# Weaving both borders of an attention stage into the tiles of the FFN stages beside it

### Which function is being tuned?

```python
x = x + 0.5 * ffn(layernorm(x))
x = x + attn(layernorm(x))          # 16 heads of 8, causal, window of 32 keys
x = x + 0.5 * ffn(layernorm(x))

def ffn(x):
    top = argmax(x @ gate_w.T + gate_b + expert_bias)
    for e in range(8):
        y_e = relu(x @ w1[e] + b1[e]) @ w2[e] + b2[e]     # 128 -> 512 -> 128
        out = out + (top == e) * y_e
```

### What was edited?

In the first FFN, DVE does `all_tiles` and `segment_ends` of the second table before the first tile, and `TABLE_TILE` moves from 5 to 3. At the first border POOL does its step ahead of `add_y` of the same tile, where it did it one tile later; the last three tiles use one bank of PSUM for the second half of h and one for y (`LAST_WOVEN`), which leaves two banks for turning batch 0 and projecting its q and k inside those tiles. At the second border `normalise(15)` and `step_weigh` come before the second FFN begins, the later steps sit earlier among its tiles, POOL does the last steps (whose scatters complete `sorted_x`) before `add_y` of tiles 0 and 1, and four of the eight pad stores go from SP's queue to ACT's. The block ends without GpSimd's drain.

```diff
@@ -50,7 +50,8 @@
...
 FIRST_HALF = HALF_TILES + EXPERTS - 1
-TABLE_TILE = 5
+TABLE_TILE = 3
+PAD_TILE = 7
...
@@ -383,7 +384,7 @@
...
         N_GATE, N_ATTENTION = 5, 7
-        block = ctx.enter_context(nc.Block())
+        block = ctx.enter_context(nc.Block(no_gpsimd_drain=True))
...
@@ -422,7 +423,7 @@
...
                 sp.wait_ge(pads_known, L + 1)
-                for e in range(EXPERTS):
+                for e in range(EXPERTS // 2 if L else EXPERTS):
                     row = sp.value_load(pad_row[L][0:1, e:e + 1], min_val=0, max_val=(SPARE - 1) * P)
...
@@ -538,7 +539,7 @@
...
                     mask_previous(b - 1, 1 - s)
-                if 0 <= p < BATCH // 2 and b < BATCH:
+                if 0 <= p < BATCH // 2 and b != BATCH + 1:
                     scatter_rows()
...
@@ -549,7 +550,7 @@
...
                         normalised(AN[:, o], b + 3, 4 * o).then_inc(an_ready, 1)
-                if 0 <= p < BATCH // 2 and b >= BATCH:
+                if b == BATCH + 1:
                     scatter_rows()
...
@@ -572,15 +573,15 @@
...
                 for b, at in AHEAD_STEPS:
-                    if j == at + 1:
+                    if j == at:
                         straight_step(step, b)
...
             for J in range(FTILES, 2 * FTILES):
-                if J == FTILES + 2:
+                if J == FTILES:
                     straight_step(step, BATCH + 3)
                     straight_step(step, BATCH + 4)
-                if J == FTILES + 5:
+                if J == FTILES + 1:
                     straight_step(step, BATCH + 5)
...
@@ -599,6 +600,13 @@
...
+            def store_pads(L):
+                act.wait_ge(pads_known, L + 1)
+                for e in range(EXPERTS // 2, EXPERTS):
+                    row = act.value_load(pad_row[L][0:1, e:e + 1], min_val=0, max_val=(SPARE - 1) * P)
+                    act.dma_start(xs_d[L][bass.ds(row, P), :], pads[:]).then_inc(pads_stored[L], 16)
...
@@ -648,6 +656,8 @@
...
                     j = J + 1 - first
+                    if L == 1 and j == PAD_TILE:
+                        store_pads(L)
                     if j == FIRST_TILES:
...
@@ -665,14 +675,14 @@
...
-            def qk_copy(b, s):
+            def qk_copy(b, s, bank=QK_B):
                 act.wait_ge(qk_full, b + 1)
...
                     nc.scalar.activation(QH[:, s, :, h * QB:(h + 1) * QB],
-                                         PS[:, QK_B, 0:SEQ].rearrange("p (k q) -> p k q", q=QB), ACT.Identity,
+                                         PS[:, bank, 0:SEQ].rearrange("p (k q) -> p k q", q=QB), ACT.Identity,
                                          bias=BQM[:, h:h + 1], scale=const("head_col")[:, h:h + 1])
-                nc.scalar.activation(KS[:, s, QB:KPAD], PS[:, QK_B, SEQ:2 * SEQ], ACT.Identity,
+                nc.scalar.activation(KS[:, s, QB:KPAD], PS[:, bank, SEQ:2 * SEQ], ACT.Identity,
                                      bias=BQKV[:, 1:2]).then_inc(qk_ready, 1)
...
@@ -736,18 +746,23 @@
...
             act.sem_inc(act_phase, 1)
-            ffn(0, lambda j, half: None)
+            def first_batch(j, half):
+                if (j, half) == (FTILES - 2, 0):
+                    at_copy(0, 0)
+            ffn(0, first_batch)
             act.wait_ge(w_attention, 16 * N_ATTENTION)
...
             act.wait_ge(bufs_zeroed, 1)
-            attention_schedule(step)
+            qk_copy(0, 0, O_B)
+            attention_schedule(step, -1)
             def drain(j, half):
+                if (j, half) == (0, 0):
+                    straight_step(step, BATCH)
                 if (j, half) == (1, 1):
-                    straight_step(step, BATCH)
-                if (j, half) == (3, 0):
                     straight_step(step, BATCH + 1)
-                if (j, half) == (4, 1):
+                if (j, half) == (3, 1):
                     straight_step(step, BATCH + 2)
...
@@ -1143,17 +1158,15 @@
...
             begin_ffn(0)
+            all_tiles(0)
+            segment_ends(3)
             dve.wait_ge(b2_halved, 1)
...
                 if j == 1:
-                    all_tiles(L)
+                    segment_of_tile(3)
                 if j == 2:
-                    segment_ends(3)
-                if j == 3:
-                    segment_of_tile(3)
-                if j == 4:
                     tile_table(3)
...
@@ -1169,26 +1182,26 @@
...
             attention_schedule(step, AHEAD_STEPS[-1][0] + 1)
-            straight_step(step_but_norm, BATCH)
+            straight_step(step, BATCH)
             begin_ffn(1)
             def drain(j, half):
-                if (j, half) == (0, 1):
-                    normalise(BATCH - 1)
+                if (j, half) == (1, 0):
+                    straight_step(step, BATCH + 1)
                 if (j, half) == (2, 1):
-                    straight_step(step, BATCH + 1)
-                if (j, half) == (3, 1):
                     straight_step(step, BATCH + 2)
+                if (j, half) == (4, 1):
+                    straight_step(step, BATCH + 3)
                 if (j, half) == (5, 1):
-                    straight_step(step, BATCH + 3)
-                if (j, half) == (6, 1):
                     dve.wait_ge(counted, 4)
...
                     segment_ends(3)
+                if (j, half) == (6, 0):
                     segment_of_tile(3)
+                if (j, half) == (6, 1):
                     tile_table(3)
...
@@ -1261,7 +1274,7 @@
...
                     for bank, full, half in ((HA_B[s], ha_full, 0), (h_second_bank(J, HB_B), hb_full, FC // 2)):
-                        if half and woven(J - 1) and bank == h_second_bank(J - 1, HB_B):
+                        if half and J > first and bank == h_second_bank(J - 1, HB_B):
                             pe.wait_ge(hb_ready, done(J - 1))
...
@@ -1277,7 +1290,7 @@
...
                     bank = y_bank(J, Y_B)
-                    if woven(J - 1) and bank == y_bank(J - 1, Y_B):
+                    if J > first and bank == y_bank(J - 1, Y_B):
                         pe.wait_ge(y_ready, done(J - 1))
...
@@ -1302,10 +1315,10 @@
...
-            def project_qk(b, s):
+            def project_qk(b, s, bank=QK_B):
                 pe.wait_ge(at_ready, b + 1)
-                mm(PS[:, QK_B, 0:SEQ], WQ[:], AT[:, s, :], start=True, stop=True)
-                mm(PS[:, QK_B, SEQ:2 * SEQ], WK[:], AT[:, s, :], start=True, stop=True).then_inc(qk_full, 1)
+                mm(PS[:, bank, 0:SEQ], WQ[:], AT[:, s, :], start=True, stop=True)
+                mm(PS[:, bank, SEQ:2 * SEQ], WK[:], AT[:, s, :], start=True, stop=True).then_inc(qk_full, 1)
...
@@ -1458,33 +1471,41 @@
...
             pe.wait_ge(dve_phase, 1)
-            ffn(0, lambda j, half: None)
+            def first_batch(j, half):
+                if (j, half) == (FTILES - 3, 1):
+                    pe.wait_ge(w_attention, 16 * N_ATTENTION)
+                    turn_a(0, 0)
+                if (j, half) == (FTILES - 2, 1):
+                    pe.wait_ge(y_ready, done(FTILES - LAST_WOVEN - 1))
+                    project_qk(0, 0, O_B)
+            ffn(0, first_batch)
+            pe.wait_ge(weights_turned, 1)
+            pe.wait_ge(qk_ready, 1)
+            turn_a(1, 1)
+            scores(0, 0)
+            project_qk(1, 1)
             pe.wait_ge(y_ready, done(FTILES - 1))
-            pe.wait_ge(act_phase, 2)
-            pe.wait_ge(dve_phase, 2)
-            pe.wait_ge(w_attention, 16 * N_ATTENTION)
-            pe.wait_ge(weights_turned, 1)
-            attention_schedule(step)
+            project_v(0, 0)
+            attention_schedule(step, 0)
             straight_step(step_products, BATCH)
             pe.wait_ge(s_read, BATCH)
+            straight_step(step_weigh, BATCH)
             def drain(j, half):
-                if (j, half) == (0, 1):
-                    straight_step(step_weigh, BATCH)
+                if (j, half) == (0, 0):
+                    straight_step(step_turns, BATCH)
+                if (j, half) == (1, 0):
+                    straight_step(step_products, BATCH + 1)
                 if (j, half) == (1, 1):
-                    straight_step(step_turns, BATCH)
+                    straight_step(step_turns, BATCH + 1)
                 if (j, half) == (2, 1):
-                    straight_step(step_products, BATCH + 1)
-                if (j, half) == (3, 0):
-                    straight_step(step_turns, BATCH + 1)
+                    straight_step(step_products, BATCH + 2)
                 if (j, half) == (3, 1):
-                    straight_step(step_products, BATCH + 2)
+                    straight_step(step_turns, BATCH + 2)
                 if (j, half) == (4, 1):
-                    straight_step(step_turns, BATCH + 2)
+                    straight_step(step_products, BATCH + 3)
                 if (j, half) == (5, 1):
-                    straight_step(step_products, BATCH + 3)
-                if (j, half) == (6, 1):
```

(3 more changed lines are left out.)

### Where does the old version spend its time?

One profiled execution on the slowest core, in us unless ns is written; L12 is line 12 of the kernel. 1 busy time (PEld: TensorE's weight loads), 2 busy tenths in 40 slices (PEclk: granted clock), 3 DMA queues, 4 the chain that ended last, 5 costly groups with the idle time before them and its releaser, 6 DMA issues.

```text
span 426.0 us, 16723 instructions
## 1 busy us (share of the span) xinstructions
PE 336.6 (79%) x6222; PEld 309.9 (73%) x6222; DVE 283.7 (67%) x944; ACT 249.5 (59%) x579; POOL 264.0 (62%) x300
## 2 busy tenths in 40 slices
PE   0837788899997698889888888896689509999990
PEld 0726687899997586778767777775579509999980
DVE  4735368577877258778787887698656804877860
ACT  3506145477775379777776878774136205777760
POOL 8487787355555817655588798977553762454550
PEclk9999999899999869999999999999569957999996
DMA  7996643543360120000000001100050344433200
GB/s 209 346 344 190 191 145 113 138 121 108 88 179 17 31 73 3 5 3 5 4 28 30 28 29 43 41 28 30 16 152 7 129 148 127 113 110 103 61 19 1
DMA packets 33697, 37.86 MB, mean 89 GB/s; under 512 B 5549, under 2 KB 28210, under 8 KB 33616
## 3 DMA queue, kind: packets, MB, share of 16 engines
q1 hardware_dynamic: 27184, 23.64, 19.8%
q0 software_dynamic: 5568, 12.73, 8.6%
q10 hardware_dynamic: 864, 0.42, 0.5%
HBM read 20.06 MB, written 17.63 MB: 88 GB/s over the span
## 4 chain that ended last, share of the span: by engine, by line
PE 59%; issue 10%; DVE 9%; ACT 8%; POOL 7%; DMA 3%; DVEq 1%; SPq 0%; ACTq 0%; POOLq 0%
PE PS L1207 55%; ACT QH L672 3%; POOL sorted_x L492 3%; PE PS L1256 2%; ACT OT L699 1%; POOL rstd L509 1%; PE PS L1212 1%; ACT ROWS L608 1%; POOL out_x L499 1%; DMA ROWS<-in_L_attn_x 1%; DMA xs<-sorted_x 1%; PE PS L1302 1%; DVE stats L788 1%; DMA sorted_x<-ROWS,slot 1%; DVE E L1004 1%
## 5 line engine op out<-in xcount | busy, mean ns | idle before, releaser
L1207 PE MATMUL PS<-xT,w1s 128*128 128x128 f32 x624 | 89.1, 289 | 6.9 <-DVE w1s L948 6.8
L1207 PEld LDWEIGHTS PS<-xT,w1s 128*128 128x128 f32 x624 | 81.6, 204 | 9.0 <-issue 7.3
L1207 PE MATMUL PS<-w2s,hT 128*128 128x128 f32 x624 | 85.7, 282 | 0.2
L1207 PEld LDWEIGHTS PS<-w2s,hT 128*128 128x128 f32 x624 | 78.5, 197 | 0.9 <-ACT w2s L637 0.6
L492 POOL DMA_INDIRECT sorted_x<-ROWS,slot x64 | 63.7, 995 | 22.6 <-issue 16.3
L967 DVE TENSOR_SCALAR hT<-PS,B 128x128 f32<-128x128 f32 x156 | 47.6, 347 | 40.5 <-PE PS L1207 39.2
L630 ACT ACTIVATE hT<-PS,B 128x128 f32<-128x128 f32 x156 | 49.2, 364 | 38.7 <-PE PS L1207 38.6
L499 POOL DMA_INDIRECT out_x<-xs x39 | 38.4, 985 | 37.3 <-DVE xs L984 31.2
L499 POOL DMA_INDIRECT y_by_token<-xs x39 | 38.5, 986 | 35.0 <-DVE xs L984 32.8
L528 POOL TENSOR_TENSOR PU<-PT,C 128x1024 f32<-128x1024 f32 x16 | 32.3, 2018 | 37.4 <-DVE PT L1020 37.3
L623 ACT COPY xT<-PS 128x128 f32<-128x128 f32 x78 | 20.7, 266 | 48.5 <-PE PS L1256 42.2
(11 more groups left out here) (121 smaller groups left out, 663.9 us busy)
## 6 DMA issues: line engine op xcount, KB each, us to landing
xs<-sorted_x SPq DMA_DIRECT2D x78, 130.0 KB, 2.2
sorted_x<-pads SPq DMA_DIRECT2D x16, 130.0 KB
ROWS<-in_L_attn_x SPq DMA_DIRECT2D x8, 256.0 KB, 6.8
W<-in_L_ffn_w SPq DMA_DIRECT2D x1, 2048.0 KB, 8.2
ROWS<-y_by_token SPq DMA_DIRECT2D x8, 256.0 KB, 3.9
sorted_x<-pads SPq DMA_DIRECT2D x2, 910.0 KB
sorted_x<-ROWS,slot POOLq DMA_INDIRECT x64, 2.6
y_by_token<-xs POOLq DMA_INDIRECT x39, 2.3
```

What stands on the lines that cost most here:

```text
L1207: return nc.tensor.matmul(*a, skip_group_check=True, **k)
```

### How fast was the old version?

| what | value |
|---|---|
| time, median of 3 runs | 425.25 us (424.14 to 425.30) |
| the profiled execution, its own time | 427.83 us |
| span of that execution in the trace | 426.0 us |
| PE busy | 336.6 us (79%) |
| DVE busy | 283.7 us (67%) |
| ACT busy | 249.5 us (59%) |
| POOL busy | 264.0 us (62%) |
| PE busy in 336 to 350 us, the second border | 0.43 of 14 us |
| PE busy in 140 to 148 us, the first border | 4.79 of 8 us |

### Did it help?

Change in run time: -5.8%.

The changed kernel takes 400.85 us (median of 4 runs, 399.99 to 401.75), the kernel before 425.27 us beside it; the ratio is 0.9417, with a 95% interval of 0.9366 to 0.9467. That is 24.4 us less. The profiled executions took 399.99 us after (span 398.2 us) and 427.83 us before (span 426.0 us), so the two traces differ by 27.8 us: the profiled execution of before was 2.6 us above its median.

A forecast was written before the change was run, and what follows sets the result against it. PE was taken to bound the steady FFN tiles but to wait at the borders for other engines' ordered lists. Terms 8.5 + 6 + 1.5 + 1 = 17 us, about 16 after returned waits, gave 409 us, between 401 and 418.

The forecast's parts named there:

- The drain: End of the block: dropping GpSimd's closing drain shortens the 9.3 us after the last out_x issue, perhaps by 1 us.
- The first tables: First FFN: sooner tables return about 2 us of PE idling at tile 9's load, less a ReLU delay: 1.5 us.
- The wait for the rows of tile 9: First FFN: tile 9's load at 74.44 waited for the table, PE idling about 2 us; sooner tables return it.
- The later first ReLU: Start of the first FFN: a delay taken off the gain from sooner tables, leaving 1.5 us; no size of its own.
- The first border: First FFN to attention: POOL's earlier normalisation, batch 0's work inside the last tiles and a better clock give 6 us together.
- GpSimd's steps a tile sooner: End of the first FFN: POOL's late normalisation holds DVE and so PE; moving it ahead of y gives about 2.3 us.
- Batch 0's projection and the clock: Before the first scores: projection and q copy inside the last tiles, about 2.5 us; shorter gap may return 1.5 us of half clock.
- The second border: Attention to second FFN, the largest term: row scatters ahead of y and sooner slots, less a delayed first tile, counted 8.5 us.
- The scatters can begin when the slots are there: 7.3 us less: Before the second FFN's waiting tile: with rows ahead of y, the last four row scatters need not follow out_x scatters.
- the earlier drain steps bring the slots forward by a tile, about 2.5 us: Second FFN's start: last routing slots come sooner, but weigh and normalise ahead delay the first tile by about 1.9 us.
- Halving them keeps them off the path: Second FFN's start: pad stores take 8.2 us on one queue; halving them there keeps them from delaying PE's next tile.
- Waits in the tighter woven tiles: Tiles with chains squeezed in: some of the 17 us sum returns as waits, leaving about 16 us.

### Why was the prediction too cautious?

The direction and the places were right: 409 us (401 to 418) was predicted and 400.85 us measured, just below the range. The kernel became 24.4 us faster because TensorE waits less at three places between its even stretches, and because nothing waits for a drain of GpSimd's behind its last one. Between the profiled executions, which are 27.8 us apart, the first border gave 8.3 us, the closing drain 7.3 us, the first tables 5.7 us and the second border 4.6 us; the other 2 us lie in stages that vary as much between kernels that share their code. In the even stretches both kernels take the same 1.79 us of matmuls per tile. Put back alone, the drain cost 7.1 us (407.96 us), the tables 6.0 us (406.85 us), the first border 9.7 us (410.56 us, of which the trace puts 7.5 us at the border), and GpSimd's order at the second border 3.8 us (404.61 us).

- **The drain, predicted "perhaps by 1 us", measured 7.3 us.** This is the step that failed, and the largest error: with 7.3 us in its place the prediction's own sum would have come to about 403 us, inside its range. The stretch from the last out_x issue to the end was 10.3 us before and 3.0 us after, and 10.3 us again with the drain alone put back. The prediction saw the 9.3 us that follow that issue and gave only 1 us of them to the drain, without a row for it. The trace of before held the price: GpSimd's sequencer is in one DRAIN instruction for 10.01 us from 415.7 us on, while SyncE, which waits for the last scatters to land, was through at 418.3 us. So the last 7.7 us of the span held little but the drain, and dropping it gave 7.3 us. The row is in the view of the source line at which the block ends, and not among the busy times.
- **The first tables, predicted 1.5 us, measured 5.7 us.** The wait for the rows of tile 9 (1.9 us in the trace) was counted. Two things were not: the two tiles behind the wait ran at a granted clock of 0.50 in part (with the tables late they took 2.69 and 2.42 us in place of 1.79 us), and the tiles ahead of the wait were slower, by 1.9 us in all, with VectorE's table work in front of three of their weight copies. The later first ReLU for which the prediction took something off did not come: the first matmuls of the FFN begin at 54.49 us, 0.15 us sooner than before.
- **The first border, predicted 6 us, measured 8.3 us.** The mechanism was right, and the size was too small. GpSimd's steps a tile sooner: predicted 2.3 us, 2.3 us when put back alone. Batch 0's projection and the clock were predicted 2.5 + 1.5 us and are the other 6 us: the scores of batch 0 no longer come behind 2.2 us without matmuls, and the clock stays at 1.00 over the whole border where it was 0.50 from 146 to 154 us. With the border put back the clock fell again, in two places. How the 6 us divide between the shorter chain and the clock was not tried by itself.
- **The second border, predicted 8.5 us, measured 4.6 us to the next tile.** Here the prediction was too high. Its three terms for this border (7.3 us for the order of the scatters, 2.5 us for sooner slots, 1.9 us off for a later first tile) give 7.9 us; the 0.6 us to 8.5 us have no term. "The scatters can begin when the slots are there: 7.3 us less" held in kind: they begin 6.4 us sooner behind the slots. What failed is that "the earlier drain steps bring the slots forward by a tile, about 2.5 us", net of the delay. The slots did come a tile sooner, behind the `up` of the seventh tile in place of the eighth (2.3 us apart before), but the seventh tile came 2.5 us later in its stage, 2.0 us of which were there at the first tile, behind the weigh and normalise steps. So on balance the slots came no sooner (15.02 us sooner in a stage that began 15.12 us sooner). And a cost was missed: with the rows sooner, the row scatters and the eight pad stores on two queues are in flight together, and the last row scatter lands in 4.37 us instead of 2.46 us. With GpSimd's order put back, and the scatters behind the pads again, it landed in 2.44 us. The two steps ahead of the FFN were not put back by themselves, so that their part is read from the two traces alone.
- **"Halving them keeps them off the path"**, said of the pad stores, held by a hair: the last pad landed 0.2 us ahead of the last row scatter. With all pads on one queue the next tile waited for the last pad and came 1.7 us later, though the scatter landed in 2.62 us there. The pads are off the path, but they slow what is on it.
- **Waits in the tighter woven tiles,** for which 1 us was taken off, were there and cost little: PE waits 0.47 us for a y bank in the last tile of the first FFN, which lies in the 8.3 us, and 1.57 us for one in the second FFN, just ahead of a stretch in which it stands 5.5 us for sorted rows in any case.

The errors partly cancel: the drain, the first tables and the first border were set too low by 6.3, 4.2 and 2.3 us, the second border too high by 3.9 us. That the sum would have been in the range with the drain alone put right is luck in part.

### What carries over to other kernels?

A wait can be dearer than its length: look at the granted clock of the matmuls behind it and at the tiles ahead of it, and count those as well; but a wait can also cost its length and no more, as GpSimd's steps one tile late did (2.3 us). The stretch behind the last instruction belongs to the kernel too; if it is much longer than a store takes to land, look at the sequencers' instructions of the line at which the block ends, which the busy times leave out. When transfers are moved to be earlier, look at what else is in flight at that time, and sum each part from the same named pieces in both traces before saying which part gave what. A part is known no better than the same stage repeats in kernels that share its code: 0.03 us at the first border here, 1.4 us at the second, 3 us in attention.

### What did the runs show of the hardware that was not expected?

- GpSimd's DRAIN at the end of the block took 10.01 us in both kernels that have it (10010 and 10008 ns), after a stage with 39 out_x scatters, and made the end 7.3 us later (tail of 10.3 us with it, 3.0 us without). Whether its length depends on the scatters was not tried.
- Pad stores from two queues slow a row scatter. With four pad stores on SP's queue and four on ACT's, issued from 321.4 to 325.2 us, the last scatter of 128 rows landed in 4.37 us (3.90 to 4.29 us in four more traces); with the eight on SP's queue alone, issued from 321.2 to 329.8 us, in 2.62 us; with the pads landed before it, in 2.44 to 2.46 us. The Trainium skill (DMA: Bandwidth & Descriptors, Issuing engines are not separate DMA queues) says that transfers run on the same 16 DMA engines whichever engine starts them, and that starting them from several saves only the time of the issuing. This case agrees: the two queues issue the pads in 3.78 us instead of 8.56 us, and the next tile came 1.7 us sooner for it; but the row scatter beside them took 1.75 us longer to land than beside one queue.
- An idle stretch does not decide the clock by its length alone. Before one late tile PE stood 2.40 us in one kernel, and the clock stayed at 1.00, as it did behind 2.41 us at that tile in the kernel before; in a third kernel it stood 2.39 us before the same tile, and the clock was at 0.50 in the next 2 us window. Behind 1.9 us, at the first tables, it fell to 0.50 as well. What decides was not tried.
